# Attention and FP4 feed-forward block: one bank for the transposed probabilities, score pair 1 in the gate and up banks, and a new order on every engine

## The diff under test

Five things change.

- The eight transposes of the probabilities all use one bank, `ps_probsT[0]`; the other takes v, the values' product and the second half of the projection. x's transpose, q, and u's transpose use `ps_b`, and the transposes of the hidden tiles `ps_a`, `ps_b`, `ps_a`, `ps_up`.
- The scores of row tile 1 go to `ps_gate` and `ps_up`, and are issued right behind those of tile 0.
- ScalarE writes the negated means of both norms, and GpSimd adds them where it subtracted the means.
- The order of the work in a step is new on each engine, and in part a piece belongs to another step; GpSimd's first norm stands ahead of its steps.
- The helpers take a range of tiles, which is always all of them here.

```diff
-        ps_xT, ps_q, ps_k, ps_v = ps_a, ps_gate, ps_a, ps_up
-        ps_pT = (ps_probsT[1], ps_probsT[0], ps_probsT[1], ps_probsT[1], ps_probsT[0], ps_probsT[1], ps_probsT[0], ps_probsT[1])
-        ps_attn, ps_proj, ps_uT = ps_b, (ps_gate, ps_a), ps_b
-        ps_hT = (ps_up, ps_b, ps_gate, ps_up)
+        ps_s = (ps_score, (ps_gate, ps_up), ps_score, ps_score)
+        homes = dict(xT=ps_b, q=ps_b, k=ps_a, v=ps_probsT[1], attn=ps_probsT[1], proj0=ps_gate, proj1=ps_probsT[1], uT=ps_b,
+                     T=(ps_probsT[0], ps_probsT[0], ps_probsT[0], ps_probsT[0], ps_probsT[0], ps_probsT[0], ps_probsT[0], ps_probsT[0]),
+                     G=(ps_gate, ps_gate, ps_gate, ps_gate), U=(ps_up, ps_up, ps_up, ps_up),
+                     H=(ps_a, ps_b, ps_a, ps_up))
...
-                    ins = pool.tensor_scalar(x_norm[:, t, :], x_in[b % 2][:, t, :], moments1[:, t, 0:1],
-                                             rstd1[:, t:t + 1], ALU.subtract, ALU.mult)
+                    ins = pool.tensor_scalar(x_norm[:, t, :], x_in[b % 2][:, t, :], neg_mean1[:, t:t + 1],
+                                             rstd1[:, t:t + 1], ALU.add, ALU.mult)
...
+            def negate_mean_in(b):
+                act.activation(neg_mean1[:, :], moments1[:, :, 0], ACT.Copy, scale=-1.0).then_inc(neg_mean1_done, 1)
...
-                    ins = pe.matmul(ps_score[h][:, :], qT[b % 2][head_rows(h), qt * P:(qt + 1) * P],
+                    ins = pe.matmul(ps_s[qt][h][:, :], qT[b % 2][head_rows(h), qt * P:(qt + 1) * P],
                                     kT[b % 2][head_rows(h), :], start=True, stop=True)
```

More of the change, by code:

```diff
@@ L48, in block_kernel @@
     WB = WCOLS // FP4_BLOCK
+    ALL, FRONT, BACK = range(T), range(T // 2), range(T // 2, T)
     with ExitStack() as ctx:
@@ L204, in flat, with cols, span, home @@
             return ap.rearrange("p t d -> p (t d)")
+        def cols(ts):
+            return slice(ts.start * P, ts.stop * P)
+        def span(ts, n):
+            return slice(ts.start * n, ts.stop * n)
+        def home(name, b, part=ALL):
+            if (name, b, part) in late:
+                return late[name, b, part]
+            return homes[name][part] if isinstance(part, int) else homes[name]
         def head_rows(h):
             return slice(h * DH, (h + 1) * DH)
-        def steps(step, oldest):
-            for n in range(B + oldest):
+        def steps(step, first, end):
+            for n in range(first, end):
                 step(n, lambda age: 0 <= n - age < B)
@@ L237, in step @@
             def step(n, has):
[L238 to L245, removed]
+                if has(8) and n - 8 >= 2:
+                    wait(sp, x_bias_done, n - 9)
+                    load(n - 8)
+                if has(13):
+                    wait(sp, y_done[2], n - 12)
+                    store(n - 13)
+            steps(step, 0, 29)
             for i in range(2):
@@ L354, in _, with ramp @@
-            steps(step, oldest=5)
+            def ramp():
+                wait(pool, moments1_done, 1)
+                rstd_in(0)
+                wait(pool, rstd1_done, 1)
+                wait(pool, neg_mean1_done, 1)
+                normalise_in(0)
+            def step(n, has):
+                if has(2):
+                    wait(pool, moments2_done, n - 1)
+                    rstd_mid(n - 2)
+                    wait(pool, rstd2_done, n - 1)
+                    wait(pool, neg_mean2_done, n - 1)
+                    normalise_mid(n - 2)
+                if has(3):
+                    wait(pool, hid_inv_done[0], n - 2)
+                    scale_hidden(n - 3, 0)
+                    wait(pool, hid_inv_done[1], n - 2)
+                    scale_hidden(n - 3, 1)
+                    wait(pool, hid_grid_done[0], 2 * (n - 3) + 2)
+                    rescale_hidden(n - 3, 0)
+                    wait(pool, hid_grid_done[1], 2 * (n - 3) + 2)
+                    rescale_hidden(n - 3, 1)
+                    wait(pool, hid_inv_done[2], n - 2)
+                    scale_hidden(n - 3, 2)
+                    wait(pool, hid_inv_done[3], n - 2)
+                    scale_hidden(n - 3, 3)
+                if has(2):
+                    wait(pool, u_inv_done, n - 1)
+                    scale_u(n - 2)
+                if has(3):
+                    wait(pool, hid_grid_done[3], 2 * (n - 3) + 2)
+                    rescale_hidden(n - 3, 3)
+                    wait(pool, hid_grid_done[2], 2 * (n - 3) + 2)
+                    rescale_hidden(n - 3, 2)
+                if has(2):
+                    wait(pool, u_grid_done, n - 1)
+                    rescale_u(n - 2)
+                if has(-1):
+                    wait(pool, moments1_done, n + 2)
+                    rstd_in(n + 1)
+                    wait(pool, rstd1_done, n + 2)
+                    if n in (0, 1):
+                        wait(pool, neg_mean1_done, n + 2)
+                    normalise_in(n + 1)
+                if has(0):
+                    wait(pool, half_done, n)
+                    if n == 0:
+                        wait(pool, x_loaded[n % 2], loads(n))
+                    bias_residual(n)
@@ L414, in step @@
                 if has(4):
+                    wait(act, uT_psum, n - 3)
+                    copy_uT(n - 4)
+                if has(2):
+                    wait(act, max_done[4], n - 1)
+                    exponential(n - 2, 4)
+                    wait(act, probsT_psum[1], n - 1)
+                    copy_probsT(n - 2, 1)
+                if has(4):
                     wait(act, gate_psum[0], n - 3)
                     tanh(n - 4, 0)
[L417 to L420, removed]
                     wait(act, gate_psum[1], n - 3)
@@ L423, in step @@
                 if has(2):
[L424 to L429, removed]
+                    wait(act, probsT_psum[2], n - 1)
+                    copy_probsT(n - 2, 2)
+                if has(1):
+                    wait(act, x_normT_psum, n)
+                    copy_normT(n - 1)
+                if has(3):
+                    wait(act, moments2_done, n - 2)
+                    negate_mean_mid(n - 3)
+                if has(2):
+                    wait(act, probsT_psum[3], n - 1)
+                    copy_probsT(n - 2, 3)
                 if has(4):
@@ L432, in step @@
                     tanh(n - 4, 2)
-                if has(1):
-                    wait(act, x_normT_psum, n)
-                    copy_normT(n - 1)
                 if has(2):
[L437 to L446, removed]
+                    wait(act, max_done[6], n - 1)
+                    exponential(n - 2, 6)
                     wait(act, probsT_psum[4], n - 1)
@@ L451, in step @@
                     rounder_hidden(n - 4, 0)
+                if has(2):
+                    wait(act, max_done[7], n - 1)
+                    exponential(n - 2, 7)
                 if has(1):
@@ L454, in step @@
                     copy_k(n - 1)
+                if has(4):
+                    wait(act, gate_psum[3], n - 3)
+                    tanh(n - 4, 3)
                 if has(2):
-                    wait(act, probsT_psum[3], n - 1)
-                    copy_probsT(n - 2, 3)
-                    wait(act, max_done[7], n - 1)
-                    exponential(n - 2, 7)
-                    wait(act, max_done[6], n - 1)
-                    exponential(n - 2, 6)
                     wait(act, probsT_psum[5], n - 1)
@@ L466, in step @@
                     rounder_hidden(n - 4, 1)
+                if has(1):
+                    wait(act, q_psum, n)
+                    copy_q(n - 1)
+                if n == 2:
+                    copy_ffn_weights()
                 if has(2):
@@ L469, in step @@
                     copy_probsT(n - 2, 6)
+                if has(4):
+                    wait(act, hidT_psum[0], n - 3)
+                    copy_hidT(n - 4, 0)
+                if has(1):
+                    wait(act, v_psum, n)
+                    copy_v(n - 1)
+                if has(0):
+                    wait(act, moments1_done, n + 1)
+                    negate_mean_in(n)
+                if has(2):
                     wait(act, probsT_psum[7], n - 1)
                     copy_probsT(n - 2, 7)
-                if n == 2:
-                    copy_ffn_weights()
+                if has(4):
+                    wait(act, hid_v_done[2], n - 3)
+                    rounder_hidden(n - 4, 2)
+                if has(1):
+                    wait(act, max_done[1], n)
+                    exponential(n - 1, 1)
+                    wait(act, max_done[0], n)
+                    exponential(n - 1, 0)
                 if has(4):
@@ L477, in step @@
                 if has(1):
-                    wait(act, q_psum, n)
-                    copy_q(n - 1)
+                    wait(act, max_done[3], n)
+                    exponential(n - 1, 3)
                 if has(3):
@@ L482, in step @@
                     rounder_u(n - 3)
-                if has(4):
```

(191 more changed lines are left out.)

406 lines of the change are left out of this document (123 added, 283 removed).

## The computation

```python
def _attention(x, ...):
    q = x @ wq_w.T + wq_b; k = x @ wk_w.T + wk_b; v = x @ wv_w.T + wv_b   # 2 heads of 64
    A = softmax(q @ k.T / 8, axis=-1)
    return (A @ v) @ wo_w.T + wo_b

def fp4_quant_dequant(x):          # blocks of 16 along the last dim
    scale = maximum(max(abs(xb)) / 6, 1e-12)
    return nearest_of_grid(xb / scale) * scale      # 0 .5 1 1.5 2 3 4 6

x = x + _attention(_layernorm(x), ...)
u = _layernorm(x)
h = silu(fp4_linear(u, w_gate)) * fp4_linear(u, w_up)
x = x + fp4_linear(h, w_down)
```

## Where the time went without the edit

| | before |
|---|---|
| time, median of 3 runs (us) | 478.64 (477.39 to 479.14) |
| time of the profiled execution (us) | 480.01 |
| its span (us) | 478.1 |
| TensorE matmul busy in the span | 436.8 us, 91% |
| VectorE, GpSimd, ScalarE busy | 82%, 65%, 64% |
| stage 100 to 200 us: TensorE, VectorE, ScalarE, GpSimd busy (us) | 99.63, 89.56, 71.94, 73.69 |
| stage 200 to 300 us: the same | 99.62, 90.99, 72.01, 72.32 |
| stage 440 to 460 us (of 20 us): the same | 11.27, 12.72, 6.35, 9.02 |
| copy of transposed probabilities (ScalarE, L387), mean | 599 ns |

### Its profile

The page is one execution under the profiler, slowest core; times in us unless marked ns, Lnnn a source line. Parts: engine busy times, 40 slices in busy tenths (PEclk is TensorE's granted clock), DMA queues, the critical chain, the costliest instruction groups (busy, mean ns, idle before and its releaser), DMA issues.

```text
span 478.1 us, 7279 instructions
## 1 busy us (share of the span) xinstructions
PE 436.8 (91%) x2449; PEld 263.9 (55%) x2449; DVE 390.3 (82%) x1137; ACT 305.5 (64%) x694; POOL 310.7 (65%) x381
## 2 busy tenths in 40 slices
PE   3887999999999999999999999999999999986555
PEld 2453545656566574756565655647575656453424
DVE  3565379797998989897979899898989798987674
ACT  1374757686767868686867677686768676653322
POOL 5613466868768586877686785858776867464622
PEclk9898899999999999999999999999999999999797
DMA  4000000000101010101001010101010000000000
GB/s 111 22 1 23 0 24 0 25 21 1 45 2 45 0 45 1 45 1 43 3 1 45 0 47 0 45 0 46 0 46 1 15 10 0 23 1 22 1 22 22
DMA packets 18886, 9.65 MB, mean 20 GB/s; under 512 B 1121, under 2 KB 18850, under 8 KB 18850
## 3 DMA queue, kind: packets, MB, share of 16 engines
q1 hardware_dynamic: 18850, 9.20, 6.8%
HBM read 5.00 MB, written 4.19 MB: 19 GB/s over the span
## 4 chain that ended last, share of the span: by engine, by line
PE 73%; ACT 13%; DVE 8%; POOL 4%; issue 1%; SPq 1%; DMA 0%; ACTq 0%
PE ps_b L863 12%; PE ps_score L851 11%; PE ps_probsT L857 10%; PE ps_gate L880 6%; PE ps_up L894 5%; ACT probsT L387 5%; PE ps_up L884 4%; PE ps_gate L870 3%; ACT probs L382 3%; PE ps_b L894 3%; PE ps_up L843 3%; PE ps_gate L836 3%; PE ps_gate L894 3%; PE ps_up L889 2%; DVE neg_max L568 2%; DVE hid L619 2%
## 5 line engine op out<-in xcount | busy, mean ns | idle before, releaser
L382 ACT ACTIVATE probs<-ps_score,neg_max 128x512 f32<-128x512 f32 x128 | 87.6, 687 | 33.6 <-DVE neg_max L568 31.8
L568 DVE TENSOR_REDUCE neg_max<-ps_score 128x1 f32<-128x512 f32 x128 | 85.8, 684 | 24.7 <-PE ps_score L851 22.9
L857 PEld LDWEIGHTS ps_probsT<-ident,probs 128*128 128x128 f32 x512 | 58.6, 143 | 55.7 <-ACT probsT L387 23.1
L857 PE MATMUL ps_probsT<-ident,probs 128*128 128x128 f32 x512 | 79.6, 284 | 6.8 <-ACT probs L382 4.2
L293 POOL TENSOR_TENSOR hid_v<-hid_v,hid_shrunk 128x352 f32<-128x352 f32 x64 | 53.8, 851 | 41.5 <-DVE hid_v L637 41.5
L851 PE MATMUL ps_score<-kT,qT 64*128 64x512 f32 x256 | 74.5, 659 | 1.5 <-ACT probs L382 1.3
L387 ACT ACTIVATE probsT<-ps_probsT 128x512 f32<-128x512 f32 x128 | 72.9, 599 | 1.2 <-PE ps_probsT L857 1.0
L289 POOL TENSOR_TENSOR hid_v<-hid,hid_inv 128x352 f32<-128x352 f32 x64 | 53.5, 847 | 19.8 <-DVE hid_inv L630 19.8
L863 PE MATMUL ps_b<-probsT,v 128*64 128x512 f32 x256 | 58.5, 598 | 1.3 <-ACT probsT L387 0.7
L880 PE MATMUL ps_gate<-gateT,uT 128*128 128x352 f32 x128 | 50.6, 476 | 5.2 <-DVE gated L615 4.4
L401 ACT ACTIVATE tanh_g<-ps_gate 128x352 f32<-128x352 f32 x64 | 29.6, 462 | 38.1 <-PE ps_gate L880 38.1
(11 more groups left out here) (105 smaller groups left out, 838.3 us busy)
## 6 DMA issues: line engine op xcount, KB each, us to landing
x_in<-in_x SPq DMA_DIRECT2D x16, 256.0 KB, 3.1
out_x<-y SPq DMA_DIRECT2D x16, 256.0 KB, 2.4
fw<-in_w_down SPq DMA_DIRECT2D x1, 176.0 KB, 2.4
fw<-in_w_gate SPq DMA_DIRECT2D x2, 64.0 KB, 2.2
fw<-in_w_up SPq DMA_DIRECT2D x2, 64.0 KB, 2.1
w_raw<-in_wq_w SPq DMA_DIRECT2D x1, 64.0 KB
w_raw<-in_wk_w SPq DMA_DIRECT2D x1, 64.0 KB
w_raw<-in_wv_w SPq DMA_DIRECT2D x1, 64.0 KB
```

Of the source, the lines that this page charges most:

```text
L382: act.activation(probs[s][:, :], ps_score[s % H][:, :], ACT.Exp, bias=neg_max[:, s:s + 1], accum_out=row_sum[b % 2][:, s:s + 1]).then_inc( ...
L568: dve.tensor_reduce(neg_max[:, s:s + 1], ps_score[s % H][:, :], AX.X, ALU.max, negate=True).then_inc(max_done[s], 1)
L857: ins = pe.transpose(ps_pT[s][:, k * P:(k + 1) * P], probs[s][:, k * P:(k + 1) * P], ident[:, :])
```

## Timing with the edit

New time over old: 0.951, so faster.

| | before | after |
|---|---|---|
| time, median of 4 runs of each (us) | 478.89 (477.39 to 480.89) | 455.10 (453.36 to 455.64) |
| ratio | | 0.951, 95% interval 0.948 to 0.954 |
| span of the profiled execution (us) | 478.1 | 453.5 |
| period of the steady stretch (us per batch) | 26.12 | 24.73 |
| span less 16 periods (fill and drain, us) | 60.2 | 57.8 |

The kernel is 4.9% faster. The last row is worked out: 478.1 - 16 x 26.12 and 453.5 - 16 x 24.73. Counted so, with a full period for each of the 16 batches, 22.2 us of the 24.6 us by which the span is shorter come from the period and 2.4 us from fill and drain. In the traces only 12 of the 15 intervals between one product with the values and the next are steady; their sum fell from 313.5 to 296.8 us, 16.6 us less.

The account below looks back on a forecast made before the run. TensorE was taken to set the pace, busy 99.6 of 100 us. Gaps shorter by 0.57 us per batch save 8.5 us over 15 intervals, the drain adds 3: 478.6 - 8.5 + 3 = 473 us, range 463 to 485.

Parts of the forecast that it names:

- the size of the gaps: TensorE's row, steady stretch: gaps shrink by 0.57 us per batch, 8.5 us over 15 intervals.
- half-array stretches: TensorE's row: leaving one costs 0.16 us; three instead of five per batch saves 0.32 us.
- waiting for a copy: TensorE's row: a transpose starts 0.85 us after an up product instead of 0.60; this 0.25 us wait should go.
- GpSimd's work stays the same: Both norms: negated means add 32 small ScalarE instructions, on an engine with slack; GpSimd's work is unchanged.
- the longer drain: End of the kernel: 17.5 us of matmuls from q projection to last down product, before 13.6; drain grows 2 to 3 us.
- One bank for eight transposes: Transposes of probabilities: at least 1 us of other matmuls between any two, so one bank suffices.
- The way to slower: VectorE's chain meets TensorE late, or the single bank delays four transposes 0.25 us each, 488 us; chance of slower 0.26.

## Review

### Why the prediction was wrong

The direction was right and the size was not: 473 us was forecast (463 to 485), 455.1 measured, 23.8 us less than before instead of 5.5.

The step that failed is the size of the gaps: 0.57 us per batch were forecast to go from TensorE's row, 0.32 at half-array stretches (score pairs, values and projection, whose matmuls use half of the array) and 0.25 of waiting for a copy. 1.39 us went, 0.78 and 0.61. Two further steps failed with it, the one that GpSimd's work stays the same, and the longer drain.

**Main cause of the outcome.** The time from one batch to the next, the period, fell from 26.12 to 24.73 us. That is 16.6 us over the 12 steady intervals of the trace; the other 8.0 us of the shorter span lie nearer its ends and were not taken apart. Two parts of the change make the period. The new banks and TensorE's new order made its row of matmuls 1.39 us shorter. The negated means turned GpSimd's subtraction (0.80 us an instruction) into an addition (0.45 us), which took 1.4 us out of a loop from the second norm through ScalarE, VectorE and TensorE back to it; without that the loop sets the period. With the changed kernel's banks and orders and the subtraction the kernel took 476.6 us at a period of 26.07; with the old banks and orders and the addition 477.5 us at 26.12; with both 455.1 us. Taken so, each alone is worth 0.3% or less, both together 4.9%. The run with the subtraction still had ScalarE copy the means, for which GpSimd waited 0.67 us before the second norm. Without that copy the new orders alone might give a period of about 25.4 us, an estimate from that wait, which was not run.

**"GpSimd's work stays the same" failed.** An instruction of its norms took 447 ns instead of about 800. The prediction priced the negated means as 32 small ScalarE instructions on an engine with slack, and took adding and subtracting to cost the same. The mean of a norm instruction in the profile of before, about 800 ns for 128x128, was not questioned. Had the addition cost as much as the subtraction, nearly nothing would have come of the shorter row: 476.6 us, 0.3% less than the kernel before. So the right direction was in part luck.

**Half-array stretches: right mechanism, sized too small.** The forecast was 0.16 us for each of two stretches less, 0.32 per batch. Measured from the starts of the matmuls the gaps at these stretches fell by 0.78 us per batch. The 0.16 counted only the score pair's own delay, and that too low: 1.06 us against four values matmuls' 0.90, a spacing that itself holds 0.14 us of gap in 3.59; against the 0.86 us of a pair or of q's projection it is 0.20. Missing were the 0.09 us before a stretch and the 0.05 to 0.10 us that the group behind it still loses. Splitting the two score pairs of the changed kernel again cost 0.39 us per batch. Putting a transpose between the values and the scores as well cost only 0.15 more, so the price depends on what the stretch ends with. The Trainium skill says in "TensorEngine Tiling (Array Packing)", section "Key Properties", that changing the tiling mode drains TensorE. The traces agree for the borders between full-array products and score pairs (0.09 us going in, 0.2 to 0.3 coming out), but not between the values' half-column and the scores' half-row products, where the values take 3.59 us to hand over, the same as before a full-array transpose.

**Waits: right place, half the number.** The forecast was one wait of 0.25 us. Gaps of 0.61 us per batch away from the half-array stretches went; 0.31 of that around the transpose of probabilities 5, whose bank ScalarE had still to read. With such a wait put back into the changed kernel, forecast at 0.26 us, the period grew by 0.60 us, as the projection then also started late, for a reason that was not followed up.

**One bank for eight transposes: held.** With at least 1.0 us of other matmuls between two of them, the gaps of the steady stretch show no transpose of probabilities that starts late for its bank.

**Drain: wrong sign, small.** Forecast to grow by 2 to 3 us from the longer way from q to the last down product; fill and drain together shrank by 2.4 us (60.2 to 57.8). In the steady stretch that way was three periods and 13.4 us before, 91.8 us, and three periods and 16.9 us after, 91.1 us: the matmuls beyond the three periods did become more, as forecast, but the shorter period outweighs them. What shortened the two ends was not tested.

**The way to slower.** It named the chain through VectorE meeting TensorE late, or the single bank making four transposes wait. That a loop through VectorE lay close was right: 24.67 us, an estimate (26.07 less four times 0.35), against a row of 24.73. But only the bank was given a price, 488 us, and such a wait did not come; the loop was not looked for, nor the part of GpSimd, 72% busy, in it.

### What to carry to other kernels

In a pipeline that repeats, find both limits before pricing a change: the row of the busiest engine, summed from the starts of its instructions, and the longest loop that comes back to the same instruction one period later. The period is the longer of the two, so shortening one of them shows only down to the length of the other. Here that hid nearly all of the gain both times when one part of the change was left out. An engine at 72% can stand in that loop, and then only the instructions in the loop count: the same 0.35 us an instruction saved in the first norm moved the period by 0.07 us and the time not at all (455.2 us without it).

### What the runs showed of the hardware

- On GpSimd a tensor-scalar instruction of 128x128 floats that subtracts one per-partition value and multiplies by another took 797 to 801 ns (798 and 807 in the kernel before, which read the means from another layout); with the addition in place of the subtraction, same operands and layout, 447 ns.
- A half-array score pair between full-array products costs TensorE 0.34 to 0.40 us beyond its 0.86 us of columns: 0.09 to 0.10 us ahead of it, 0.20 within, 0.05 to 0.10 in the group behind it. A second pair right behind the first adds nothing to that: the two take 1.92 us, 0.86 more than the 1.06 of one.
- With a transpose that waited about 0.3 us for its bank the period was 0.60 us longer; the other 0.28 are at the projection.
